# Gated cross attention with a mixture of experts: the first operands packed into two arrays, the keys and values ahead of x, and new instruction orders

## The chip, the cores and the metric

The kernel runs on the 8 cores of one Trainium2 chip. Each core works on 4 of the 32 batch elements with its own copy of all weights; the cores exchange nothing. The metric is the device time in microseconds of the slowest core; lower is better.

## What is computed

One layer: layer norm of x, cross attention of 16 heads (16 wide) onto 77 context rows, a gated residual, a second layer norm, and a feed-forward part of one shared expert and 8 routed experts, of which each token takes the best two. Cut to what matters:

```python
def reference(x, ctx_512, g_xattn, g_ffn, ...):      # x 32x256x256, ctx_512 32x77x128
    x = x + tanh(g_xattn[0]) * xattn(layernorm(x), ctx_512, ctx_512, Wq, bq, Wk, bk, Wv, bv, Wo, bo)
    x = x + tanh(g_ffn[0]) * ffn(layernorm(x), router, experts_gate, ..., shared_down)

def xattn(q, k, v, ...):
    qh, kh, vh = heads(q @ Wq + bq), heads(k @ Wk + bk), heads(v @ Wv + bv)
    attn = softmax(qh @ kh.T / 4)
    return merge(attn @ vh) @ Wo + bo

def ffn(x, ...):
    shared = (silu(x @ shared_gate) * (x @ shared_up)) @ shared_down
    coef = top2(softmax(x @ router))
    routed = sum(coef[e] * ((silu(x @ gate[e]) * (x @ up[e])) @ down[e]) for e in range(8))
    return routed + shared
```

## The kernel before

Everything stays in SBUF for the whole run, and the kernel is written engine by engine: each engine has a list of small steps (Python functions such as `keys(0)` or `norm(1)`) that it runs in exactly the written order, and each step waits for counting semaphores. There is no scheduler; the lists at the end of each engine's block are the order of the work.

The arguments of a step are the batch element (0 to 3 of the core) and a part of it. For one batch element:

- `norm_stats`, `inv_std1`, `norm` (VectorE, GpSimd, ScalarE) normalise the 256 rows of x into `xh`; `turn_x` (TensorE, line 320) transposes them into `ps_a`, `x_out` (VectorE) copies them out, and `queries` (line 336) multiplies them with the query weights. `queries_hi` and `queries_lo` add the bias and split the result in two parts.
- `keys` (line 344) and `values` (line 354) multiply the context of all four batch elements with the key and value weights, once. `keys_hi`, `keys_lo`, `values_out` copy the results out; `keys_spread` (GpSimd) spreads the keys over a block-diagonal tile, and twelve DMAs on SP (`spread_values`) do so with the values.
- `scores` (line 365) has 8 steps per batch element; each is followed by `maxima` (VectorE) and `exps` (ScalarE). `turn_p`, `probs_out`, `attend`, `normalise`, `turn_o`, `attended_out`, `out_proj`, `residual` finish the attention.
- `norm2_stats`, `inv_std2`, `norm2`, `turn_x2`, `x2_hi`, `x2_lo` normalise again; `route`, `top2`, `route_exp`, `coefs`, `turn_coefs`, `coefs_out` find the coefficients of the experts, which go through DRAM to all partitions.
- `gate_up` (line 466) has 10 chunks of hidden units per batch element, and `gate_tanh`, `gate`, `hidden`, `weighted`, `hidden_hi`, `hidden_lo` lead to `down` (line 490); `add_up` and `store` end it.

The work of different batch elements is interleaved by hand. Until the first operands arrive, TensorE multiplies a tile of zeros, `nought`, with itself (`keep_warm`, line 328; called fillers here). That tile is written by VectorE in `invariants()`, with three small tiles of constants; `invariants()` is called from inside `norm_stats(0)`, ahead of its wait for x:

```python
            def norm_stats(b):
                if b == 0:
                    invariants()
                dve.wait_ge(l_x[b], 16)
```

All transfers are issued by SP in the order of its block: x of batch 0, the constants (an identity, a mask, biases, gains), the context, the key, value and query weights, then the rest. `bv_spread` (VectorE, line 866) spreads the value bias from the constants over rows that `bias_through_wo` (TensorE, line 307) multiplies with the output weights.

Of the kernel before, what the change touches and what calls it, by code (L numbers as in the profile page):

```python
# [20 lines left out]
P = 128  # L21
# [53 lines left out]
def build(nc, x, ctx_in, consts_in, bo_in, wq_in, wk_in, wv_in, wo_in, wr_in, wg_in, wu_in, wd_in, out):  # L75
    with ExitStack() as ctx:
# [10 lines left out]
        consts = sb("consts", [P, CS_W])  # L87
        ident = consts[:, 0:P]
        key_mask = consts[:, CS_MASK:CS_MASK + HG]
        iota = consts[:, CS_IOTA:CS_IOTA + E]  # L90
        bq = consts[:, CS_BQ:CS_BQ + KD]
        bv = consts[:, CS_BV:CS_BV + KD]
        gains = sb("gains", [P, 3])
        bk = consts[:, CS_BK:CS_BK + QG]
# [8 lines left out]
        wq = sb("wq", [P, KD, D])  # L103
        wk = sb("wk", [P, QG, P])
        wv = sb("wv", [P, D])
# [17 lines left out]
        cT = sb("cT", [P, B, LK])  # L123
# [55 lines left out]
        (l_consts, l_bo, l_wq, l_wk, l_wv, l_wo, l_wr) = sems("l_consts l_bo l_wq l_wk l_wv l_wo l_wr")  # L179
        l_x = sems("l_x0 l_x1 l_x2 l_x3")  # L180
        l_c, l_v = sems("l_c l_v")
# [48 lines left out]
        def _(sp):  # L230
# [66 lines left out]
        def _(pe):  # L297
# [42 lines left out]
            def keys(g):  # L340

                pe.wait_ge(l_c, 16)
                pe.wait_ge(l_wk, 16)
                mm((ps_gu if g // 2 else ps_s)[:, g % 2, 0:B * LK], wk[:, g], cT[:].rearrange("p b k -> p (b k)"),  # L344
                   start=True, stop=True).then_inc(a_k, 1)

            def values(h):

                pe.wait_ge(l_c, 16)
                if h == 0:  # L350
                    pe.wait_ge(l_wv, 16)
                bank = ps_c if h else ps_b
                for b in range(2 * h, 2 * h + 2):
                    last = mm(bank[0:LK, (b % 2) * D:(b % 2 + 1) * D], cT[:, b], wv[:], start=True, stop=True)
# [142 lines left out]

            keep_warm(42); keys(0); keys(1); keys(2); turn_x(0); values(0); values(1); queries(0); keys(3)
            scores(0, 0); scores(0, 1); bias_through_wo(); scores(0, 2); scores(0, 3); turn_p(0, 0, 0); turn_x(1)
            scores(0, 4); turn_p(0, 0, 1); scores(0, 5); turn_p(0, 0, 2); queries(1); scores(0, 6); scores(0, 7)  # L500
            attend(0, 0); scores(1, 0); turn_p(0, 1, 0); turn_p(0, 1, 1); turn_p(0, 1, 2); scores(1, 1)
            attend(0, 1); scores(1, 2); turn_o(0); scores(1, 3); out_proj(0); scores(1, 4); turn_p(1, 0, 0)
            scores(1, 5); turn_p(1, 0, 1); turn_p(1, 0, 2); attend(1, 0); turn_x2(0); scores(1, 6); scores(1, 7)
            turn_p(1, 1, 0); gate_up(0, 0); gate_up(0, 1); turn_p(1, 1, 1); turn_p(1, 1, 2); route(0)
            gate_up(0, 2); attend(1, 1); turn_coefs(0); down(0, 0); turn_x(2); gate_up(0, 3); queries(2)
            turn_o(1); gate_up(0, 4); scores(2, 0); scores(2, 1); out_proj(1); scores(2, 2); down(0, 1)
            gate_up(0, 5); scores(2, 3); scores(2, 4); turn_p(2, 0, 0); gate_up(0, 6); down(0, 2); turn_p(2, 0, 1)
            scores(2, 5); turn_p(2, 0, 2); down(0, 3); gate_up(0, 7); down(0, 4); turn_x2(1); gate_up(0, 8)
            gate_up(0, 9); route(1); scores(2, 6); down(0, 5); scores(2, 7); down(0, 6); attend(2, 0)
            turn_coefs(1); down(0, 7); turn_p(2, 1, 0); turn_x(3); gate_up(1, 0); queries(3); turn_p(2, 1, 1)  # L510
            down(0, 8); turn_p(2, 1, 2); gate_up(1, 1); scores(3, 0); scores(3, 1); down(0, 9); gate_up(1, 2)
            scores(3, 2); gate_up(1, 3); attend(2, 1); gate_up(1, 4); turn_o(2); down(1, 0); gate_up(1, 5)
            scores(3, 3); turn_p(3, 0, 0); down(1, 1); out_proj(2); scores(3, 4); scores(3, 5); down(1, 2)
            turn_p(3, 0, 1); turn_p(3, 0, 2); gate_up(1, 6); down(1, 3); scores(3, 6); gate_up(1, 7); scores(3, 7)
            turn_x2(2); turn_p(3, 1, 0); down(1, 4); down(1, 5); attend(3, 0); gate_up(1, 8); route(2)
            turn_p(3, 1, 1); turn_p(3, 1, 2); down(1, 6); gate_up(1, 9); gate_up(2, 0); attend(3, 1)
            turn_coefs(2); gate_up(2, 1); turn_o(3); down(1, 7); down(1, 8); out_proj(3); gate_up(2, 2)
            gate_up(2, 3); down(1, 9); gate_up(2, 4); down(2, 0); turn_x2(3); gate_up(2, 5); down(2, 1)
            gate_up(2, 6); gate_up(2, 7); route(3); down(2, 2); down(2, 3); gate_up(2, 8); gate_up(2, 9)
            turn_coefs(3); down(2, 4); down(2, 5); down(2, 6); gate_up(3, 0); down(2, 7); gate_up(3, 1)  # L520
            gate_up(3, 2); down(2, 8); down(2, 9); gate_up(3, 3); gate_up(3, 4); down(3, 0); gate_up(3, 5)
            down(3, 1); down(3, 2); gate_up(3, 6); gate_up(3, 7); down(3, 3); gate_up(3, 8); down(3, 4)
# [4 lines left out]
        def _(act):  # L527
# [36 lines left out]
            def queries_hi(b, g):  # L564
# [3 lines left out]
                if b == 0:  # L568
                    act.wait_ge(l_consts, 16)
# [478 lines left out]
```

## Time and profile before

| | |
|---|---|
| median of 3 runs | 177.41 us (177.01 to 191.09) |
| the profiled execution | 177.6 us |
| its span on the slowest core, from the first to the last instruction | 175.6 us |
| spans of the eight cores | 172.0 to 175.6 us |
| TensorE matmul busy | 163.1 us, 93% |
| ScalarE, VectorE, GpSimd busy | 99.9, 97.0, 110.8 us |

The profile is of one execution, and its page is of the slowest core. PE is TensorE's matmul, PEld its weight load, DVE is VectorE, ACT ScalarE, POOL GpSimd, SP the engine that issues the DMAs. Times count from the start of the span. An fp32 matmul of the code shows as two in the trace, a fp32r one as one.

### The profile page before, as it was taken

How to read it: one execution, taken by the hardware profiler on the slowest of the kernel's cores; microseconds unless marked ns; L12 is line 12 of the kernel's file. 1: busy time of each engine (PE TensorE's matmuls, PEld its weight loads, DVE VectorE, ACT ScalarE, POOL GpSimd, SP SyncE). 2: the span in 40 equal slices, each digit the busy share in tenths (PEclk: the TensorE clock that was granted, in tenths of full speed). 3: DMA queues.
4: the chain of work that ended last, by engine and by line, in shares of the span. 5: the costliest groups of instructions: out<-in, count | busy, mean ns of one | idle time of the engine just before them, and what ended most of it. 6: DMA issues, size and time to landing. Idle time of an engine off the chain costs nothing.

```text
span 175.6 us, 3693 instructions; the slowest of 8 cores (172.0 to 175.6 us)
## 1 busy us (share of the span) xinstructions
PE 163.1 (93%) x1238; PEld 153.6 (87%) x1238; DVE 97.0 (55%) x298; ACT 99.9 (57%) x298; POOL 110.8 (63%) x142
## 2 busy tenths in 40 slices
PE   7598788877999999999999999999999999999993
PEld 7466478756898998999999999999999999999993
DVE  2044868958559288258458527266646462364342
ACT  2235999998936397686565674943317425333440
POOL 8528254999994239997760984343617857688550
PEclk9999999999999999999999999999999999999999
DMA  5996117800000240000250100000061100710001
GB/s 91 252 296 232 40 33 231 301 36 0 0 4 0 49 196 2 6 2 0 32 213 0 60 0 4 2 0 4 2 241 30 33 0 2 243 52 7 4 0 60
DMA packets 6109, 12.11 MB, mean 69 GB/s; under 512 B 709, under 2 KB 3916, under 8 KB 5580
## 3 DMA queue, kind: packets, MB, share of 16 engines
q1 hardware_dynamic: 6092, 11.89, 21.5%
q8 instruction: 10, 0.16, 0.4%
q14 instruction: 7, 0.06, 0.1%
HBM read 10.47 MB, written 1.08 MB: 66 GB/s over the span
## 4 chain that ended last, share of the span: by engine, by line
PE 71%; ACT 8%; DMA 8%; DVE 7%; issue 3%; SPq 1%; POOL 0%; DVEq 0%; ACTq 0%; POOLq 0%
PE ps_gu L466 30%; PE ps_d L490 13%; PE ps_c L397 7%; ACT pr L585 4%; DMA ffn_whole<-coef_scratch 4%; PE ps_c L416 3%; DMA wk<-in_wk 3%; PE ps_s L365 3%; PE ps_c L384 2%; PE ps_a L336 2%; PE ps_s L490 2%; PE ps_b L384 2%; ACT qs L575 1%; PE ps_s L344 1%; DVE wg L858 1%
## 5 line engine op out<-in xcount | busy, mean ns | idle before, releaser
L972 POOL TENSOR_TENSOR h<-hf,h 128x256 fp32r<-128x256 f32 x38 | 27.8, 736 | 15.3 <-ACT h L638 15.0
L466 PE MATMUL ps_gu<-x2T,wg 128*128 128x256 f32 x240 | 36.5, 287 | 0.3 <-issue 0.3
L466 PE MATMUL ps_gu<-x2T,wu 128*128 128x256 f32 x240 | 35.3, 282 | 0.0
L585 ACT ACTIVATE pr<-ps_s,mx 128x77 f32<-128x77 f32 x128 | 30.8, 338 | 6.9 <-DVE mx L737 6.5
L466 PEld LDWEIGHTS ps_gu<-x2T,wg 128*128 128x128 f32 x240 | 31.4, 189 | 0.6 <-issue 0.5
L466 PEld LDWEIGHTS ps_gu<-x2T,wu 128*128 128x128 f32 x240 | 31.6, 188 | 0.0
L490 PE MATMUL ps_d<-wd,h 128*128 128x256 f32 x210 | 31.5, 286 | 0.0
L967 POOL TENSOR_TENSOR hf<-hf,ffn_whole 128x256 f32<-128x256 f32 x32 | 23.3, 736 | 9.4 <-DVE hf L838 6.4
L623 ACT ACTIVATE ffn_whole<-ps_gu 128x256 f32<-128x256 f32 x31 | 11.9, 385 | 29.6 <-PE ps_gu L466 29.6
L490 PEld LDWEIGHTS ps_d<-wd,h 128*128 128x128 f32 x210 | 27.6, 189 | 0.1
L950 POOL TENSOR_TENSOR kbd<-kt,consts 128x616 fp32r<-128x616 f32 x16 | 19.5, 1221 | 11.4 <-DVE kt L721 7.3
L830 DVE SCALAR_TENSOR_TENSOR ffn_whole<-ffn_whole,ps_gu 128x256 f32<-128x256 f32 x31 | 13.0, 420 | 21.1 <-ACT ffn_whole L623 21.0
L838 DVE TENSOR_TENSOR hf<-ps_gu,ffn_whole 128x256 f32<-128x256 f32 x40 | 16.9, 423 | 11.6 <-POOL ffn_whole L959 9.8
L397 PE MATMUL ps_c<-vbd,pT 128*128 128x136 f32 (+1 forms) x160 | 20.1, 279 | 1.5 <-DVE pT L747 1.5
L397 PEld LDWEIGHTS ps_c<-vbd,pT 128*128 128x128 f32 (+1 forms) x160 | 19.2, 189 | 2.0 <-DVE pT L747 2.0
L638 ACT CAST h<-hf 128x256 fp32r<-128x256 f32 x40 | 16.0, 404 | 5.7 <-PE ps_s L490 2.4
L737 DVE TENSOR_REDUCE mx<-ps_s 128x4 f32<-128x308 f32 x32 | 15.1, 473 | 7.4 <-PE ps_s L365 6.9
L365 PE MATMUL ps_s<-kbd,qs 128*128 128x308 f32 x64 | 15.6, 336 | 2.3 <-ACT pr L585 1.5
L959 POOL TENSOR_TENSOR ffn_whole<-ffn_whole 128x256 f32<-128x256 f32 x9 | 6.6, 730 | 13.1 <-ACT ffn_whole L628 12.9
L365 PEld LDWEIGHTS ps_s<-kbd,qs 128*128 128x128 f32 x64 | 9.8, 189 | 4.9 <-DVE qs L730 3.1
L730 DVE SCALAR_TENSOR_TENSOR qs<-ps_a,consts,qs 64x256 fp32r<-64x256 f32 x16 | 7.7, 483 | 6.8 <-ACT qs L575 6.3
L575 ACT ACTIVATE qs<-ps_a,consts 64x256 fp32r<-64x256 f32 x16 | 7.5, 468 | 3.6 <-PE ps_a L336 3.3
(110 smaller groups left out, 243.9 us busy)
## 6 DMA issues: line engine op xcount, KB each, us to landing
ffn_whole<-coef_scratch SPq DMA_DIRECT2D x4, 1024.0 KB, 5.5
ffn_whole<-in_wg SPq DMA_DIRECT2D x2, 640.0 KB, 8.0
ffn_whole<-in_wu SPq DMA_DIRECT2D x2, 640.0 KB, 9.3
ffn_whole<-in_wd SPq DMA_DIRECT2D x2, 640.0 KB, 10.1
x<-in_x SPq DMA_DIRECT2D x4, 256.0 KB, 3.1
out<-x SPq DMA_DIRECT2D x3, 256.0 KB, 2.2
wk<-in_wk SPq DMA_DIRECT2D x1, 256.0 KB, 5.4
wq<-in_wq SPq DMA_DIRECT2D x1, 256.0 KB, 5.5
```

The lines of the kernel that those rows point to most:

```text
L365: last = mm(ps_s[:, s % 2, 0:HALF], qs[:, g, t * P:(t + 1) * P], kbd[:, n, g], start=(n == 0), stop=(n == 1))
L397: last = mm(ps_c[:, m * VW:(m + 1) * VW], pT[0:rows, t, at], vbd[0:rows, i, :, m, b], start=(i == 0), stop=(i == NB - 1))
L466: last = mm(ps_gu[:, n_ch % 2, at:at + S], w2[:, w, k, c * P:(c + 1) * P], x2T[:, b % 2, a, k], start=(n == 0), stop=(n == 3 * KD - 1))
L490: last = mm(d_cols(b, t), h2[:, n_ch % HBUF, a, t * P:(t + 1) * P], wd[:, w, column_of(b, m)], start=(m == 0 and n == 0 and (t == 0 or b = ...
L585: last = nc.scalar.activation(pr[:, t, m, at:at + LK], ps_s[:, s % 2, j * LK:(j + 1) * LK], ACT.Exp, bias=mx[:, s, j:j + 1])
L638: nc.scalar.copy(h2[:, n_ch % HBUF, 0], hf[:, n_ch % HBUF]).then_inc(f_hhi, 1)
L737: V.tensor_reduce(mx[:, s], ps_s[:, s % 2, 0:HALF].rearrange("p (j k) -> p j k", j=HPS), AX.X, ALU.max, negate=True).then_inc(a_mx, 1)
L830: V.scalar_tensor_tensor(sg[:, c], th[:, c], 1.0, ps_gu[:, c, 0:S], ALU.add, ALU.mult).then_inc(f_sg_dve, 1)
L838: V.tensor_tensor(hf[:, n_ch % HBUF], ps_gu[:, c, S:2 * S], sg[:, c], ALU.mult).then_inc(f_h, 1)
L950: G.tensor_tensor(kbd[:, :, g].rearrange("p n (j k) -> p n j k", j=HG), kt[:, b, :, g].unsqueeze(2).broadcast_to([P, 2, HG, LK]), key_mask ...
L967: G.tensor_tensor(v, v, coef_rows[b % 2][:, column_of(b, m) - NSH], ALU.mult).then_inc(f_hc, 1)
L972: G.tensor_tensor(h2[:, n_ch % HBUF, 1], hf[:, n_ch % HBUF], f32(h2[:, n_ch % HBUF, 0]), ALU.subtract).then_inc(f_hlo, 1)
```

## The change

Two arrays take the place of five. `front` (128 x 970 floats, 497 KB) holds the constants, the context and the key weights; it is the first transfer, ahead of x of batch 0. `wvq` (128 x 768 floats, 393 KB) holds the value and the query weights and is transferred behind x. What waited for the constants, the context or the key weights waits for `front`; what waited for the value or the query weights waits for `wvq`. The steps themselves stay as they are, but all four engines have new orders, and the 42 fillers become 28 ahead of `keys(0)` and 5 behind it.

```diff
-        consts = sb("consts", [P, CS_W])
-        ident = consts[:, 0:P]
+        front = sb("front", [P, CS_W + B * LK + QG * P])
+        consts = front[:, 0:CS_W]
+        ident = front[:, 0:P]
...
-        wq = sb("wq", [P, KD, D])
-        wk = sb("wk", [P, QG, P])
-        wv = sb("wv", [P, D])
+        wvq = sb("wvq", [P, (1 + KD) * D])
+        wv = wvq[:, 0:D]
+        wq = wvq[:, D:(1 + KD) * D].rearrange("p (k d) -> p k d", k=KD)
+        wk = front[:, CS_W + B * LK:CS_W + B * LK + QG * P].rearrange("p (g c) -> p g c", g=QG)
...
-        cT = sb("cT", [P, B, LK])
+        cT = front[:, CS_W:CS_W + B * LK].rearrange("p (b k) -> p b k", b=B)
...
+            sp.dma_start(front[:], front_in).then_inc(l_front, 16)
             load_batch(0)
-            sp.dma_start(consts[:], consts_in).then_inc(l_consts, 16)
-            sp.dma_start(cT[:].rearrange("p b k -> p (b k)"), ctx_in).then_inc(l_c, 16)
-            sp.dma_start(wk[:].rearrange("p g c -> p (g c)"), wk_in).then_inc(l_wk, 16)
-            sp.dma_start(wv[:], wv_in).then_inc(l_wv, 16)
-            sp.dma_start(wq[:], wq_in).then_inc(l_wq, 16)
+            sp.dma_start(wvq[:], wvq_in).then_inc(l_wvq, 16)
             sp.dma_start(bo_gained[:], bo_in).then_inc(l_bo, 16)
...
             def queries(b):
                 pe.wait_ge(a_xT, b + 1)
                 if b == 0:
-                    pe.wait_ge(l_wq, 16)
+                    pe.wait_ge(l_wvq, 16)
...
             def keys(g):
 
-                pe.wait_ge(l_c, 16)
-                pe.wait_ge(l_wk, 16)
+                pe.wait_ge(l_front, 16)
...
             def values(h):
 
-                pe.wait_ge(l_c, 16)
+                pe.wait_ge(l_front, 16)
                 if h == 0:
-                    pe.wait_ge(l_wv, 16)
+                    pe.wait_ge(l_wvq, 16)
...
             def bv_spread():
-                dve.wait_ge(l_consts, 16)
+                dve.wait_ge(l_front, 16)
                 V.tensor_copy(bv_rows, bv.unsqueeze(2).broadcast_to([P, KD, P])).then_inc(w_bvr, 1)
...
-            keep_warm(42); keys(0); keys(1); keys(2); turn_x(0); values(0); values(1); queries(0); keys(3)
+            keep_warm(28); keys(0); keep_warm(5); keys(1); keys(2); keys(3); values(0); values(1); turn_x(0)
...
-            norm_stats(0); keys_lo(0); bv_spread(); x_out(0); keys_lo(1); ones(); norm_stats(1); keys_lo(2)
+            ones(); bv_spread(); norm_stats(0); keys_lo(0); keys_lo(1); x_out(0); norm_stats(1); keys_lo(2)
```

Three places of the new orders follow; `consts` in a row of before and `front` in a row of the change name the same identity, biases and masks.

VectorE from its first instruction: `nought` is the zero tile, `on<-consts` or `on<-front` is `bv_spread`, `vn` at line 862 or 860 is `ones`, BN_STATS begins x's statistics. Before:

```order
L693 MEMSET nought 128x64
L694 MEMSET eps 128x2
L695 MEMSET half_neg 128x2
L696 MEMSET minus 128x2
L706 BN_STATS stats<-x 128x6 x2
L708 MEMSET spare 128x1
L710 BN_AGGR mv<-stats 128x2 x2
```

The change:

```order
L860 MEMSET vn 77x64
L864 COPY on<-front 128x256
L691 MEMSET nought 128x64
L692 MEMSET eps 128x2
L693 MEMSET half_neg 128x2
L694 MEMSET minus 128x2
L704 BN_STATS stats<-x 128x6 x2
L706 MEMSET spare 128x1
```

`ones` and `bv_spread` moved ahead of the four memsets of `invariants()`.

TensorE from its first instruction to the first scores (`ps_s<-kbd,qs`). Before:

```order
L328 MATMUL ps_d<-nought 128x128 x42
L344 MATMUL ps_s<-cT,wk 128x308 x2
L344 MATMUL ps_gu<-cT,wk 128x308
L320 MATMUL ps_a<-consts,xh 128x128 x4
L354 MATMUL ps_b<-wv,cT 77x256 x2
L354 MATMUL ps_c<-wv,cT 77x256 x2
L336 MATMUL ps_a<-xT,wq 128x256 x4
L344 MATMUL ps_gu<-cT,wk 128x308
L365 MATMUL ps_s<-kbd,qs 128x308 x4
L307 MATMUL ps_gu<-wo,on 128x256 x2
```

The change (`ps_s<-front` and `ps_gu<-front` are the keys, `ps_b` and `ps_c<-wvq,front` the values):

```order
L327 MATMUL ps_d<-nought 128x128 x28
L342 MATMUL ps_s<-front 128x308
L327 MATMUL ps_d<-nought 128x128 x5
L342 MATMUL ps_s<-front 128x308
L342 MATMUL ps_gu<-front 128x308 x2
L352 MATMUL ps_b<-wvq,front 77x256 x2
L352 MATMUL ps_c<-wvq,front 77x256 x2
L319 MATMUL ps_a<-front,xh 128x128 x4
L335 MATMUL ps_a<-xT,wvq 128x256 x4
L306 MATMUL ps_gu<-wo,on 128x256 x2
L363 MATMUL ps_s<-kbd,qs 128x308 x8
```

All keys and values now stand ahead of the turning of x, and the bias product ahead of the scores.

ScalarE around the copy of x2 that the first gate and up products need (`x2T<-ps_a`); `pr` are the exponentials, `pT<-ps_b` is `probs_out`, `xh` is `norm(2)`, `ffn_whole<-ps_gu` is `gate_tanh`. Before, with `norm(2)` further up:

```order
L648 CAST wu<-ffn_whole 128x2x640
L585 ACTIVATE pr<-ps_s,mx 128x77 x4
L560 ACTIVATE x2h<-x,shift,rstd 128x256 x2
L585 ACTIVATE pr<-ps_s,mx 128x77 x4
L606 CAST x2T<-ps_a 128x512
L585 ACTIVATE pr<-ps_s,mx 128x77 x8
L594 COPY pT<-ps_b 128x512
L623 ACTIVATE ffn_whole<-ps_gu 128x256 x3
```

The change:

```order
L583 ACTIVATE pr<-ps_s,mx 128x77 x4
L646 CAST wu<-ffn_whole 128x2x640
L650 CAST wr<-wr_whole 128x2x8
L583 ACTIVATE pr<-ps_s,mx 128x77 x4
L558 ACTIVATE x2h<-x,shift,rstd 128x256 x2
L583 ACTIVATE pr<-ps_s,mx 128x77 x4
L604 CAST x2T<-ps_a 128x512
L592 COPY pT<-ps_b 128x512
L621 ACTIVATE ffn_whole<-ps_gu 128x256 x2
L608 ACTIVATE ex<-ex 128x16
L549 ACTIVATE xh<-x,shift,rstd 128x256 x2
```

All exponentials of batch element 1 stand ahead of the copy of x2, and `norm(2)` behind the routing.

## Rows read from the trace of the kernel before

**Rows 1.** Cores view: span and mean granted clock of two of the eight cores
```profile
core 1: 172.0 us, clock 1.000
...
core 3: 175.6 us, clock 1.000
```

**Rows 2.** Timeline of TensorE, core 3: start, duration, what, idle before and releaser
```profile
0.99 4.66 PE L328 MATMUL ps_d<-nought 128*128 128x128 bf16 x42 [0.99 <-DVE nought L693]
7.69 2.39 PE L344 MATMUL ps_s<-cT,wk 128*128 128x308 f32 x4 [2.04 <-DMA wk<-in_wk]
9.88 1.24 PE L344 MATMUL ps_gu<-cT,wk 128*128 128x308 f32 x2
...
11.76 1.91 PE L354 MATMUL ps_b<-wv,cT 128*77 128x256 f32 x4
...
14.40 1.89 PE L336 MATMUL ps_a<-xT,wq 128*128 128x256 f32 x8
...
17.36 1.14 PE L365 MATMUL ps_s<-kbd,qs 128*128 128x308 f32 x4 [0.55 <-DVE qs L730]
```

**Rows 3.** The same of core 1
```profile
7.46 1.27 PE L344 MATMUL ps_s<-cT,wk 128*128 128x308 f32 x4 [1.83 <-DMA wk<-in_wk]
8.57 0.68 PE L344 MATMUL ps_gu<-cT,wk 128*128 128x308 f32 x2
9.09 0.60 PE L320 MATMUL ps_a<-consts,xh 128*128 128x128 f32 x4
9.53 1.03 PE L354 MATMUL ps_b<-wv,cT 128*77 128x256 f32 x4
...
11.26 1.89 PE L336 MATMUL ps_a<-xT,wq 128*128 128x256 f32 x8
...
14.22 1.15 PE L365 MATMUL ps_s<-kbd,qs 128*128 128x308 f32 x4 [0.55 <-DVE qs L730]
```

**Rows 4.** Timeline of TensorE from 43 us: two rows of core 3, one of core 1
```profile
47.32 0.95 PE L466 MATMUL ps_gu<-x2T,wg 128*128 128x256 f32 x6 [0.32 <-issue]
...
50.27 0.60 PE L384 MATMUL ps_c<-consts,pr 128*128 128x128 f32 x4
...
44.20 0.95 PE L466 MATMUL ps_gu<-x2T,wg 128*128 128x256 f32 x6 [0.31 <-issue]
```

**Rows 5.** Windows of core 3: length, busy (instructions) PE, PEld, DVE, ACT, POOL, clock, DMA
```profile
47.32:172.40 125.08, 124.42 (x1009) 122.33 (x1010) 69.28 (x222) 65.60 (x204) 78.05 (x108) 1.00 0.12 42
```

**Rows 6.** The same columns for core 0, a stretch of the start
```profile
7.84:10.90 3.06, 3.06 (x6) 2.05 (x7) 0.74 (x2) 1.14 (x3) 0.48 (x1) 0.52 0.95 286
```

**Rows 7.** Timeline of core 3, VectorE's rows up to 13 us
```profile
0.82 0.11 DVE L693 MEMSET nought<- 128x64 uint32 x1 [0.82 <-PEq L1040]
...
3.49 0.75 DVE L706 BATCH_NORM_STATS2 stats<-x 128x6 f32<-128x256 f32 x2 [2.53 <-DMA x<-in_x]
...
10.11 0.28 DVE L866 COPY on<-consts 128x256 f32<-128x256 f32 x1
...
12.01 0.69 DVE L717 COPY xT<-ps_a 128x512 f32<-128x512 f32 x1 [1.61 <-PE ps_a L320]
```

**Rows 8.** Timeline of SP on core 3: the issues of x and of the context
```profile
0.74 0.44 SPq L232 DMA_DIRECT2D x<-in_x  x1
...
1.73 0.43 SPq L250 DMA_DIRECT2D cT<-in_ctx  x1
```

**Rows 9.** Windows of core 3 (last columns: clock, DMA share, GB/s)
```profile
2.50:3.00 0.50, 0.50 (x8) 0.50 (x7) 0.00 (x0) 0.00 (x0) 0.50 (x1) 1.00 1.05 368
```

**Rows 10.** DMA issues: form, KB each, median us from issue to landing
```profile
cT<-in_ctx SPq DMA_DIRECT2D x1, 154.0 KB, 4.2
```

**Rows 11.** Timeline of ScalarE on core 3
```profile
17.64 0.52 ACT L542 ACTIVATE kt<-ps_gu,consts 128x308 fp32r<-128x308 f32 x1
...
36.34 1.10 ACT L551 ACTIVATE xh<-x,shift,rstd 128x256 f32<-128x256 f32 x2
...
44.98 0.98 ACT L585 ACTIVATE pr<-ps_s,mx 128x77 f32<-128x77 f32 x4
```

More of the change, by code:

```diff
@@ L503, in _ @@
[L503 to L512, printed above, removed]
@@ new lines, in _ @@
+            queries(0); bias_through_wo(); scores(0, 0); scores(0, 1); scores(0, 2); scores(0, 3); turn_x(1)
+            turn_p(0, 0, 0); scores(0, 4); turn_p(0, 0, 1); scores(0, 5); turn_p(0, 0, 2); queries(1)
+            scores(0, 6); scores(0, 7); attend(0, 0); scores(1, 0); turn_p(0, 1, 0); turn_p(0, 1, 1)
+            turn_p(0, 1, 2); scores(1, 1); scores(1, 2); attend(0, 1); scores(1, 3); scores(1, 4); turn_o(0)
+            out_proj(0); scores(1, 5); turn_p(1, 0, 0); scores(1, 6); turn_p(1, 0, 1); turn_p(1, 0, 2)
@@ new lines, in _ @@
+            scores(1, 7); attend(1, 0); turn_x2(0); turn_p(1, 1, 0); turn_p(1, 1, 1); turn_p(1, 1, 2)
+            gate_up(0, 0); route(0); gate_up(0, 1); attend(1, 1); turn_coefs(0); gate_up(0, 2); turn_x(2)
+            down(0, 0); gate_up(0, 3); queries(2); turn_o(1); gate_up(0, 4); scores(2, 0); scores(2, 1)
+            down(0, 1); gate_up(0, 5); scores(2, 2); out_proj(1); gate_up(0, 6); down(0, 2); scores(2, 3)
+            turn_p(2, 0, 0); down(0, 3); gate_up(0, 7); scores(2, 4); gate_up(0, 8); turn_p(2, 0, 1); scores(2, 5)
@@ new lines, in _ @@
+            norm_stats(2); residual(0); maxima(1, 5); norm2_stats(0); probs_out(1, 0, 1); probs_out(1, 0, 2)
+            maxima(1, 6); maxima(1, 7); normalise(1, 0); x2_lo(0); probs_out(1, 1, 1); probs_out(1, 1, 2)
+            gate(0, 0); hidden(0, 0); top2(0); coefs(0); gate(0, 1); norm_stats(3); normalise(1, 1); hidden(0, 1)
+            x_out(2); gate(0, 2); hidden(0, 2); queries_lo(2, 0); queries_lo(2, 1); hidden(0, 3); queries_lo(2, 2)
+            gain_half(); maxima(2, 0); queries_lo(2, 3); gate(0, 4); hidden(0, 4); gate(0, 5); maxima(2, 1)
@@ new lines, in _ @@
+            hidden(1, 3); probs_out(2, 1, 1); queries_lo(3, 3); probs_out(2, 1, 2); gate(1, 4); hidden(1, 4)
+            maxima(3, 2); normalise(2, 1); maxima(3, 3); gate(1, 5); hidden(1, 5); maxima(3, 4); residual(2)
+            maxima(3, 5); norm2_stats(2); hidden(1, 6); probs_out(3, 0, 1); maxima(3, 6); probs_out(3, 0, 2)
+            gate(1, 7); maxima(3, 7); hidden(1, 7); x2_lo(2); normalise(3, 0); probs_out(3, 1, 1)
+            probs_out(3, 1, 2); top2(2); coefs(2); gate(1, 8); hidden(1, 8); normalise(3, 1); hidden(1, 9)
@@ L908, in _ @@
+            hidden(3, 5); gate(3, 6); hidden(3, 6); gate(3, 7); hidden(3, 7); gate(3, 8); hidden(3, 8); gate(3, 9)
+            hidden(3, 9); hidden_lo(3, 8); hidden_lo(3, 9); add_up(3, 0); add_up(3, 1)
         @block.gpsimd
@@ L1036 @@
     x, context = np.asarray(x), np.asarray(ctx_512)
-    own = [{"x": np.ascontiguousarray(x[c * B:(c + 1) * B]), "ctx": np.ascontiguousarray(context[c * B:(c + 1) * B].reshape(B * LK, DC).T),
-            **every_core} for c in range(NCORES)]
+    own = []
+    for c in range(NCORES):
+        context_t = context[c * B:(c + 1) * B].reshape(B * LK, DC).T
+        own.append({"x": np.ascontiguousarray(x[c * B:(c + 1) * B]),
+                    "front": np.concatenate([consts, context_t, wk], axis=1).astype(np.float32), **every_core})
     nc = bacc.Bacc("TRN2", target_bir_lowering=False, num_devices=NCORES)
```

197 lines of the change are left out of this document (92 added, 105 removed).

## The prediction

> **What bounds the kernel now.** I read the spans of the cores first [rows 1]: they differ by 3.6 us, from 172.0 on core 1 to 175.6 on core 3, though all eight run the same program. The slowest core is the time: the profiled execution took 177.6 us for a span of 175.6, so 2.0 us lie around the span; the median of the runs is 177.41, and my sum is made against 177.6.
>
> Then TensorE's timeline on these two cores. The first scores, scores(0,0), start at 17.36 on core 3 and at 14.22 on core 1 [rows 2, 3]. The first gate and up products start at 47.32 and 44.20, 29.96 and 29.98 later [rows 4]. From there to the end of the span it is 128.3 and 127.8. So the difference between the cores is made before scores(0,0); what follows takes the same time on both. Of 47.32 to 172.40 TensorE is busy for 124.42 of 125.08 [rows 5]: after the first gate product nothing is to be won but by starting it earlier. Whoever moves scores(0,0) by 1 us moves the time by 1 us.
>
> Why core 3 is late: its 42 fillers ran from 0.99 to 5.65 (111 ns each), it idled 2.04 until the key weights landed, and the first two key products took 7.69 to 9.88, 2.19 us. On core 1 they took 7.46 to 8.57, 1.11 us [rows 2, 3]. That is the two clock levels: core 3 went on at half pace, core 1 at full pace. On core 0 the granted clock of such a stretch stands in the record, 0.52, near the 1.2 GHz level [rows 6]; on core 3 the record shows 1.00 and only the durations tell.
>
> **The change part by part.**
>
> *The start of VectorE, which the diff hardly shows.* The zero tile of the fillers is written by the first call of norm_stats. Before, that memset ran at 0.82 and TensorE began at 0.99 [rows 2, 7]. Now the spreading of the value bias, which waits for the whole front array, stands ahead of it. So not one filler runs before front has landed at some time F. Then come the copy (0.28), the memset (0.11) and the hand-over (0.06 from 0.93 to 0.99) [rows 2, 7]: with a little for waking, TensorE begins at F + 0.5. Queued behind the waiting copy are also the constants that GpSimd's inverse root needs and x's statistics. They are not late: x lands after front in any case.
>
> *F.* No row shows a transfer of front's kind (128 x 970 floats, 497 KB). From below: x, 262 KB, first in the queue and issued at 0.74, was used at 3.49 [rows 7, 8]. Front can't be earlier. With the other 235 KB at the best rate, 368 GB/s [rows 9], it is 3.49 + 0.64 = 4.13. From above: x, the constants and the context, the first three transfers, are together 497 KB too, and the context was issued at 1.73 and landed 4.2 later, at 5.93 [rows 8, 10]. I take F = 4.4, near the first, as front is one transfer at the head like x and does not wait for three issues. For the range: 3.5 to 5.9.
>
> The Trainium skill, "DMA: Bandwidth & Descriptors", section "Anatomy of one DMA", gives for one transfer (fitted on GpSimd's path) some 2.0 us plus its bytes at 436 GB/s. By that rule front would land at 0.74 + 3.1 = 3.9, an estimate, and the time be 0.5 us lower. For x it gives 2.6 against the 2.75 of the rows, but for the context 2.4 against 4.2, so the trace bears it out only at the head of the queue.
>
> *From F to scores(0,0).* 28 fillers at 111 ns [rows 2] are 3.1 us: F + 3.6. They start cold, as those of core 3 did through all 42. Then one key product, five fillers, three key products. Slow they cost 1.1, 0.55 and 3.3 us; fast 0.55, 0.28 and 1.6 [rows 2, 3]. I take the first product, the fillers and the second product slow and the rest fast: 1.1 + 0.55 + 1.1 + 1.05 = 3.8, since TensorE now works without the gap of 2 us that core 3 had. That is F + 7.4. The values at the pace of core 1, 9.53 to 11.26, 1.73: F + 9.1. The turning of x, 9.09 to 9.53, 0.44 [rows 3]. The copy of turned x, 0.69 with 0.26 of waits around it, now has no product beside it, as the values stand ahead of the turning and no more behind it: 0.95 [rows 7]. From the first query product to scores(0,0) it is 2.96 on both cores (14.40 to 17.36, 11.26 to 14.22) [rows 2, 3], and the bias product fits into its last 1.2. The sum: F + 9.1 + 0.44 + 0.95 + 2.96 = F + 13.45, at F = 4.4 that is 17.9 against 17.36.
>
> x is not what ends last: landed at about 5.4 it is normalised before the second pair of values is done, as ScalarE reaches norm(0) after the third key product, at some 12, needs 1.1, and the turning starts at 13.5. The value and query weights are third in the queue; on core 1 both had been used without a wait by 11.26 [rows 3], before F + 7.4 = 11.8.
>
> What else bounds this term: all fast after the fillers saves 1.4; the last two key products and the first values slow as on core 3 (1.91 against 1.03 of one pair [rows 2, 3]) add 1.1 + 0.9 = 2.0.
>
> The Trainium skill, "TensorE: Matmul & The Clock Gate", section "Part 1: The HAM clock gate", has it that the array starts at half rate and that activity releases it. The trace agrees: core 3's 42 fillers stay at 111 ns. By that rule fillers that begin 3.9 us later are also released later, which speaks against this change.
>
> *From scores(0,0) to the first gate product, 29.96.* ScalarE is the fullest engine here, so its moves count. The normalisation of batch 2 goes behind the routing's exponentials: -1.10. The fourth key copy goes ahead of the queries: -0.52. The last two exponentials of batch 1 now stand ahead of the copy of x2 that the gate product needs: +1.96, two of 0.98 [rows 11]. The turning of the last probabilities, which waits for one more ScalarE copy behind x2, precedes the gate product too: +0.3, an estimate from the 0.6 of such a turning [rows 4], half of it hidden. Together 30.6. GpSimd takes the inverse root of batch 2 between weight splits; nobody waits, as norm(2) comes later. The early issue of the spread values (SP waits for the value copies) is off the path.
>
> *From the first gate product to the end, 128.3.* One turning of probabilities has been done already: -0.6 [rows 4]. The same products follow in another order, and TensorE is full [rows 5]: I cost the other moves at nothing, with a bound of 0.7 on either side, the 0.66 that it idles now and as much again. The cover is products that are ready; were it gone, each wait would cost its length. 127.7.
>
> The sum: 17.9 + 30.6 + 127.7 = 176.2, and with 2.0 around it 178.2. What the transfers give is eaten by the fillers, which now wait for the transfer that they were to cover.
>
> **The rivals.**
>
> *A, the clock comes early and the middle is smoother:* no gap in TensorE's work lets every core run its keys fast, -1.4, and the middle loses 0.7. For it: core 1 does so after fillers and a gap of 1.8 us. Against: core 3 did not, and the slowest of eight decides. 176.1.
>
> *B, the change does what it says,* with the fillers at 1 us as before: keys from F = 4.4, slow at first (4.0 with the fillers between), values to 10.2, scores at 14.6. That is 3.3 less than 17.9: 174.9. For it: only the list of TensorE. Against: the order on VectorE.
>
> *C, front lands as late as the context did,* at 5.9, or the clock stays low into the values: +1.5, or +2.0, or both, 179.7 to 181.7; I take 180.0. For it: 497 KB had landed at 5.93 in the trace, and the rate fell after x. Against: that was three transfers with short rows. It is slower than before from F = 3.8 on with my other terms, and by over 2% from F = 7.2, or from 5.2 with the slow clock.
>
> **How the numbers follow.** My forecast (176.9 to 179.2) gets 0.50, A 0.25, B 0.04, C 0.21. The range from 175.6 to 180.7 takes in half of the spread of A and C. 2% of 177.41 is 3.55 us, about what a measurement of this kernel tells from no change: 173.9 and 181.0. Faster by that needs B or a lucky A: 0.06. Slower needs both halves of C: 0.09. The rest, 0.85, is no change, as cases of both signs lie within it.
>
> **What would show each step right or wrong.** On VectorE the copy on<-front comes first, at 4 to 5 us, and the memset of the zero tile behind it; fillers at 1 us would make the main step wrong (B). Then keys at about 8, scores(0,0) between 16.5 and 19 on all cores with less spread, the gate product some 30.6 later, and 127.7 from it to the end. Front before 4 or after 5.5 would make F wrong; key products of 0.55 on all cores would be A. A wait of TensorE over 1 us after the first gate product would make the last term wrong.

## Result and the profile after

The changed kernel takes 194.95 us (median of six runs, 194.42 to 195.83) against 177.53 us for the kernel before, a ratio of 1.103 with an interval of 1.097 to 1.109: slower, and far outside the predicted range. In each of the six runs at least one pair of neighbouring cores, (0,1), (2,3), (4,5) or (6,7), ran most of its span at a granted clock of 0.81; of the kernel before this happened in 4 of 64 runs (one of them, of 191.09 us, is known by its time alone). The ratios here and below leave out slow runs, those with such a pair above all, and where a kernel had a pair in every run they stand on its runs in which both dies had one.

The cores view of the changed kernel (its profiled execution took 194.42 us) answers to [rows 1]:

```profile
core 0: 192.4 us, clock 0.837
core 1: 192.0 us, clock 0.837
core 2: 175.3 us, clock 0.990
core 3: 175.0 us, clock 0.990
core 4: 173.6 us, clock 1.000
core 5: 176.2 us, clock 0.981
core 6: 174.4 us, clock 0.990
core 7: 175.7 us, clock 0.990
```

Two cores are late, by 16 us, and the clock column marks the same two. The other six end at 173.6 to 176.2. My sum was 176.2 for the slowest core: what went wrong is not in their rows, but in the clock of the two.

The page of the changed kernel (core 0), its span cut into 40 slices of 4.8 us, with the clock in tenths:

```profile
PE   0789599989999999999999999999999999999994
...
PEclk9998768888888888888888888888888888889999
```

TensorE is as full as before, but from the fourth slice almost to the end it is granted eight tenths (the 7 and the 6 hold a stretch at 0.50, from 23 to 26 us). Windows of core 0, then of core 4 (length, busy and number of instructions of PE, PEld, DVE, ACT and POOL, then clock, DMA share, GB/s); the stretch from 50.74 on answers to [rows 5]:

```profile
9.00:13.00 4.00, 4.00 (x21) 2.83 (x21) 1.08 (x2) 2.90 (x7) 2.87 (x4) 1.00 0.91 270
14.00:15.00 1.00, 0.30 (x1) 0.31 (x2) 1.00 (x3) 0.47 (x2) 0.00 (x0) 0.81 0.95 356
...
50.74:170.00 119.26, 119.26 (x847) 117.29 (x846) 59.51 (x204) 58.44 (x182) 69.45 (x94) 0.81 0.12 41
...
50.74:170.00 119.26, 119.14 (x969) 116.94 (x968) 65.79 (x211) 64.11 (x198) 77.53 (x106) 1.00 0.13 43
```

Both cores are busy in all of the 119.26 us, and core 0 gets 847 products through where core 4 gets 969. The busy share doesn't show this; the count and the clock do. The clock falls on core 0 between 13 and 14, behind four us of keys and values without a pause. It does not stay down as long as the work lasts. Two later windows of core 0, before and after the slice in which it rises:

```profile
172.00:174.00 2.00, 2.00 (x17) 2.00 (x17) 1.53 (x4) 0.12 (x1) 0.74 (x1) 0.81 0.00 0
176.00:178.00 2.00, 2.00 (x19) 2.00 (x18) 0.85 (x2) 0.69 (x2) 0.94 (x3) 1.00 0.00 0
```

TensorE is full in both, and for another 10 us and more behind them.

The start of TensorE on core 4, a core that kept its clock, answers to [rows 2, 3]:

```profile
5.64 3.17 PE L327 MATMUL ps_d<-nought 128*128 128x128 bf16 x28 [5.64 <-DVE nought L691]
8.60 1.24 PE L342 MATMUL ps_s<-front 128*128 128x308 f32 x2
...
11.57 1.02 PE L352 MATMUL ps_b<-wvq,front 128*77 128x256 f32 x4
...
13.30 0.60 PE L319 MATMUL ps_a<-front,xh 128*128 128x128 f32 x4
14.68 1.99 PE L335 MATMUL ps_a<-xT,wvq 128*128 128x256 f32 x8 [0.78 <-DVE xT L715]
...
17.75 1.07 PE L363 MATMUL ps_s<-kbd,qs 128*128 128x308 f32 x4 [0.21 <-DVE qs L728]
20.92 0.52 PE L363 MATMUL ps_s<-kbd,qs 128*128 128x308 f32 x2 [2.10 <-ACT pr L583]
```

The fillers begin at 5.64 instead of 0.99 and run into the keys without a gap, where core 3 of before idled 2.04 us. The last row has a wait of 2.10 us for the first exponentials; in the kernel before, the wait at this place was 0.78 on core 3, behind the bias product:

```profile
20.14 0.52 PE L365 MATMUL ps_s<-kbd,qs 128*128 128x308 f32 x2 [0.78 <-ACT pr L585]
```

The first gate products of core 4 and core 0 answer to [rows 4]:

```profile
46.94 0.96 PE L464 MATMUL ps_gu<-x2T,wg 128*128 128x256 f32 x6
...
50.74 1.06 PE L464 MATMUL ps_gu<-x2T,wg 128*128 128x256 f32 x6
```

From there to the end of the span it is 126.7 us on core 4 (173.6 - 46.94) and 141.7 on core 0 (192.4 - 50.74). VectorE's rows of core 4 and of core 3, and GpSimd's long memset of core 4, answer to [rows 7]:

```profile
4.20 1.32 DVE L864 COPY on<-front 128x256 f32<-128x256 f32 x1 [3.22 <-DMA front<-in_front]
5.47 0.11 DVE L691 MEMSET nought<- 128x64 uint32 x1
...
5.78 0.29 DVE L864 COPY on<-front 128x256 f32<-128x256 f32 x1 [4.81 <-DMA front<-in_front]
6.04 0.11 DVE L691 MEMSET nought<- 128x64 uint32 x1
...
0.74 4.63 POOL L939 MEMSET vbd<- 128x5440 f32 x1 [0.29 <-POOLq L1040]
```

The copy that begins at 4.20 lasts 1.32 us, the one that begins at 5.78 lasts 0.29. The difference is GpSimd's memset, which runs until 5.37 on every core. So four cores (1, 2, 4, 6), on which front landed at 3.96 to 4.23, all start their fillers at 5.64, and the other four within 0.6 behind them.

### The profile page after: what moved, and what is told of

Its sections match the earlier page's. It is cut to its first block, busy times and chain, and to the rows that moved or that the text cites. A ratio compares the mean times of both kernels' runs of the same rounds, so it can differ in the third digit from the quotient of the medians.

```text
span 192.4 us, 3668 instructions; the slowest of 8 cores (173.6 to 192.4 us)
## 1 busy us (share of the span) xinstructions
PE 179.1 (93%) x1229; PEld 170.6 (89%) x1229; DVE 95.4 (50%) x298; ACT 100.0 (52%) x298; POOL 110.0 (57%) x142
## 4 chain that ended last, share of the span: by engine, by line
PE 90%; DMA 2%; ACT 2%; DVE 2%; issue 1%; DVEq 0%
PE ps_gu L464 33%; PE ps_d L488 14%; PE ps_c L395 12%; PE ps_s L363 5%; PE ps_c L414 5%; PE ps_a L335 5%; PE ps_b L382 3%; DMA front<-in_front 2%; PE ps_c L382 2%; PE ps_d L327 2%; PE ps_s L488 2%; PE ps_b L404 1%; PE ps_a L319 1%; PE ps_a L426 1%; PE ps_a L442 1%
## 5 line engine op out<-in xcount | busy, mean ns | idle before, releaser
L464 PE MATMUL ps_gu<-x2T,wg 128*128 128x256 f32 x240 | 39.7, 307 | 0.0
L464 PE MATMUL ps_gu<-x2T,wu 128*128 128x256 f32 x240 | 38.3, 301 | 0.0
L464 PEld LDWEIGHTS ps_gu<-x2T,wg 128*128 128x128 f32 x240 | 35.2, 217 | 0.2
L464 PEld LDWEIGHTS ps_gu<-x2T,wu 128*128 128x128 f32 x240 | 34.9, 216 | 0.0
L488 PE MATMUL ps_d<-wd,h 128*128 128x256 f32 x210 | 34.8, 308 | 0.0
L488 PEld LDWEIGHTS ps_d<-wd,h 128*128 128x128 f32 x210 | 30.6, 216 | 0.2
L948 POOL TENSOR_TENSOR kbd<-kt,front 128x616 fp32r<-128x616 f32 x16 | 19.3, 1222 | 8.3 <-PE ps_s L363 7.1
L395 PE MATMUL ps_c<-vbd,pT 128*128 128x136 f32 (+1 forms) x160 | 23.8, 314 | 0.1
L395 PEld LDWEIGHTS ps_c<-vbd,pT 128*128 128x128 f32 (+1 forms) x160 | 22.9, 222 | 0.3 <-DVE pT L745 0.3
L728 DVE SCALAR_TENSOR_TENSOR qs<-ps_a,front,qs 64x256 fp32r<-64x256 f32 x16 | 7.7, 483 | 10.5 <-ACT qs L573 10.1
L573 ACT ACTIVATE qs<-ps_a,front 64x256 fp32r<-64x256 f32 x16 | 7.5, 469 | 9.9 <-PE ps_a L335 9.1
```

The costliest lines, as they stand in the source:

```text
L395: last = mm(ps_c[:, m * VW:(m + 1) * VW], pT[0:rows, t, at], vbd[0:rows, i, :, m, b], start=(i == 0), stop=(i == NB - 1))
L464: last = mm(ps_gu[:, n_ch % 2, at:at + S], w2[:, w, k, c * P:(c + 1) * P], x2T[:, b % 2, a, k], start=(n == 0), stop=(n == 3 * KD - 1))
L488: last = mm(d_cols(b, t), h2[:, n_ch % HBUF, a, t * P:(t + 1) * P], wd[:, w, column_of(b, m)], start=(m == 0 and n == 0 and (t == 0 or b = ...
L948: G.tensor_tensor(kbd[:, :, g].rearrange("p n (j k) -> p n j k", j=HG), kt[:, b, :, g].unsqueeze(2).broadcast_to([P, 2, HG, LK]), key_mask ...
```

## The experiments

Twelve kernels ran. "Pairs at 0.81" counts the runs in which at least one pair of cores had that clock. The medians are of all runs; those of e2 took 177.1 to 177.6 us without such a pair and 192.0 to 192.5 with one. The ratios are to runs of the kernel before taken together with it.

| run | first fillers | first keys, by core | pairs at 0.81 | median us | ratio (interval) |
|---|---|---|---|---|---|
| changed kernel | 5.64 to 6.20 | 8.56 to 9.11 | 6 of 6 | 194.95 | 1.103 (1.097 to 1.109) |
| e1_fillers_early | 0.99 | 4.16 to 6.47 | 1 of 7 | 176.47 | 0.991 (0.987 to 0.994) |
| e2_fillers_late | 5.64 | 8.60 to 8.61 | 3 of 6 | 184.76 | 0.997 (0.994 to 1.001) |
| e4_arrays_alone | 0.99 | 4.83 to 6.30 | 0 of 6 | 178.16 | 1.001 (0.998 to 1.005) |
| e5_orders_alone | 5.64 | 8.60 to 8.62 | 7 of 7 | 194.86 | none |
| e6_no_fillers | none | 4.10 to 5.92 | 0 of 4 | 176.23 | 0.993 (0.990 to 0.995) |
| e7_fillers_to_the_keys | 0.99 | 7.82 to 9.45 | 1 of 10 | 177.73 | 0.998 (0.996 to 1.001) |
| e8_fillers_at_landing | 4.20 to 6.24 | 7.16 to 9.20 | 1 of 10 | 178.48 | 1.003 (1.001 to 1.006) |
| e9_norm1_behind_exps | 0.99 | 4.16 to 5.51 | 0 of 6 | 175.12 | 0.987 (0.983 to 0.991) |
| e10_fillers_in_step | 5.61 to 5.62 | 8.52 to 8.58 | 6 of 6 | 194.94 | 1.095 (1.087 to 1.103) |
| e11_keys_in_step | none | 7.49 to 7.64 | 2 of 10 | 178.56 | 1.003 (1.000 to 1.006) |
| e12_fillers_in_waits | 0.99 | 4.24 to 6.61 | 0 of 6 | 175.05 | 0.984 (0.978 to 0.990) |
| e13_full_clock_in_step | 0.99 | 9.80 to 9.81 | 6 of 6 | 195.23 | 1.100 (1.096 to 1.105) |

e5 gave no ratio; the kernel before took 178.06 beside it. First fillers and keys are from the profiled execution.

**Which part of the change.** For the first four runs theory 1 was that the late fillers bring the 0.81, theory 2 that the other new orders do, theory 3 that the one wide transfer does.

e1, on VectorE's list, with the same call taken out of norm_stats:

```diff
-            ones(); bv_spread(); norm_stats(0); keys_lo(0); keys_lo(1); x_out(0); norm_stats(1); keys_lo(2)
+            invariants(); ones(); bv_spread(); norm_stats(0); keys_lo(0); keys_lo(1); x_out(0); norm_stats(1); keys_lo(2)
```

> The changed kernel with the zero tile and the three constant tiles written first on VectorE, ahead of the spreading of the value bias; nothing else differs. Theory 1 (the granted clock of 0.81 comes from fillers that start late on all cores at once and run straight into the keys): fillers at 1 us, keys at about 4.4, no core at 0.81, some 175 us. Theory 2 (it comes from the new orders behind the start): 0.81 on some cores as before the edit, some 192 to 194 us. Theory 3 (it comes from the one wide transfer and the early, dense keys and values): also 192 to 194 us.

e2, the kernel before with the copy ahead (and 28 fillers instead of 42):

```diff
-            norm_stats(0); keys_lo(0); bv_spread(); x_out(0); keys_lo(1); ones(); norm_stats(1); keys_lo(2)
+            bv_spread(); norm_stats(0); keys_lo(0); x_out(0); keys_lo(1); ones(); norm_stats(1); keys_lo(2)
```

> The kernel before with the spreading of the value bias ahead of the zero tile, so that the fillers wait for the constants, and with 28 fillers as in the change; all transfers and other orders as before. Theory 1: granted clock 0.81 on some cores, 190 to 195 us. Theories 2 and 3: clock near 1, about 178 to 179 us, as scores(0,0) comes some 1 us later.

e4 is the changed kernel with the four lists of before, e5 the kernel before with the four lists of the changed one (each a swap of the lists and nothing else).

> The two arrays and the order of transfers of the change with all four lists of the kernel before (42 fillers, which start at 1 us). Theory 3: granted clock 0.81 on some cores, 190 to 195 us. Theories 1 and 2: clock near 1; front lands at 4.2, the keys follow the fillers at 5.7 without a gap, scores(0,0) at about 14 on all cores, some 175 us.

> All four lists of the change with the arrays and transfers of the kernel before. The spreading of the value bias still stands ahead of the zero tile, so the fillers start at about 5.6. Theories 1 and 2: granted clock 0.81 on some cores, 190 to 195 us. Theory 3: clock near 1, some 178 us.

The new arrays and transfers alone cost and give nothing (1.001, 178.16 us where I had expected some 175): the keys come earlier, but TensorE then waits for x (3.50 us on core 0, 0.97 on core 1). Theory 3 falls. The orders alone have the whole loss, in 7 of 7 runs, and with the zero tile back at the front of VectorE's list it is gone but for one run of seven, all other moves kept. Theory 2 of these four falls: one call in another place decides. But e2 shows that lateness is not the whole of it: with the fillers just as late, half of the runs keep their clock.

**What about the late fillers.** In e2 and e5 the copy waits for GpSimd's memset on all cores. VectorE's rows of e2 on cores 3 and 1:

```profile
3.76 1.75 DVE L866 COPY on<-consts 128x256 f32<-128x256 f32 x1 [3.76 <-DMA consts<-in_consts]
5.47 0.11 DVE L693 MEMSET nought<- 128x64 uint32 x1
...
4.84 0.67 DVE L866 COPY on<-consts 128x256 f32<-128x256 f32 x1 [4.84 <-DMA consts<-in_consts]
5.47 0.11 DVE L693 MEMSET nought<- 128x64 uint32 x1
```

Whenever the copy begins, it ends at 5.51, and all eight cores begin their fillers at 5.64. That gave another theory, theory 2 of all later expectations and rival 1 of e7 and e8: it is the cores in step that count. e8 separates it from theory 1: the fillers late, but each core's at its own landing. Against e1:

```diff
-            invariants(); ones(); bv_spread(); norm_stats(0); keys_lo(0); keys_lo(1); x_out(0); norm_stats(1); keys_lo(2)
+            dve.wait_ge(l_front, 16)
+            invariants(); ones(); bv_spread(); norm_stats(0); keys_lo(0); keys_lo(1); x_out(0); norm_stats(1); keys_lo(2)
```

> The changed kernel with the zero tile written as soon as front has landed, ahead of the copy that GpSimd's long memset holds up until 5.4: the fillers begin late, as in the changed kernel, but each core's at its own landing, spread over 4.5 to 6.6 and not all at 5.6. Theory 1 (late fillers): 0.81 on at least one pair of cores in most runs, 194 to 196. Rival 1 (cores in step): 0.81 in fewer than half of the runs, the others 176 to 179 (first scores at 16.5 to 19.5).

VectorE's timeline of e8, on core 0 and on core 7:

```profile
4.03 0.11 DVE L691 MEMSET nought<- 128x64 uint32 x1 [4.03 <-DMA front<-in_front]
...
6.07 0.11 DVE L691 MEMSET nought<- 128x64 uint32 x1 [6.07 <-DMA front<-in_front]
```

The landings lie 2 us apart, and now the fillers do too. 0.81 in 1 of 10 runs: theory 1, as I had put it, falls. e10 changes the one wait, so that the cores are in step again without the copy:

```diff
-            dve.wait_ge(l_front, 16)
+            dve.wait_ge(w_vzero, 1)
```

> As e8_fillers_at_landing, but the zero tile is written as soon as GpSimd's long memset is done (5.4 on every core), whatever front does: the fillers begin at 5.6 on all eight cores within 0.1, without the copy ahead of them that held them together in the changed kernel. Theory 2 (it is the cores in step that brings the granted clock of 0.81: all leave the half clock together while they run the keys): 0.81 on at least one pair of cores in most runs, 194 to 196. Rival (in the changed kernel it was something else than the step, as e8 also changed the order of copy and memset): 0.81 in few runs, as in e8, 176 to 179.

6 of 6. Its windows of cores 4 and 6 (columns as above):

```profile
9.00:13.00 4.00, 4.00 (x21) 2.72 (x21) 1.08 (x2) 3.08 (x7) 3.26 (x6) 1.00 0.99 256
14.00:15.00 1.00, 0.46 (x2) 0.42 (x3) 1.00 (x3) 0.29 (x1) 0.00 (x0) 0.81 0.96 335
...
9.00:13.00 4.00, 4.00 (x21) 2.71 (x21) 1.08 (x2) 3.05 (x7) 3.35 (x6) 1.00 0.96 267
14.00:15.00 1.00, 0.49 (x2) 0.47 (x3) 1.00 (x3) 0.32 (x1) 0.00 (x0) 1.00 1.03 338
```

Up to 13 us the two cores did the same, product for product; one was then granted 0.81 and the other 1.00. So a core's own rows do not tell whether it is hit. The rows of the two cores of a pair, taken together, say more. In the four profiled executions that had such pairs (the changed kernel, e5, e10, e13) the second values (`ps_c`) begin 0.00 to 0.52 us apart on the two cores of each of the seven pairs that were hit, and 0.54 to 1.73 apart in eight of the nine that were not; the ninth, (6,7) of e10, had 0.29. In e13, described below, all eight cores begin their keys at 9.80 or 9.81, but core 1 falls to the half clock and is late with its values. Core 0, then core 1:

```profile
13.19 1.03 PE L352 MATMUL ps_c<-wvq,front 128*77 128x256 f32 x4
...
14.86 1.03 PE L352 MATMUL ps_c<-wvq,front 128*77 128x256 f32 x4
```

This pair alone kept its clock; the other six cores, within 0.01 of their partners, all ran at 0.81. It is not enough by itself: pairs of e2, e6 and e7 that were 0.02, 0.08 and 0.24 apart kept their clock. I read this from the traces afterwards; no run moved one core of a pair alone.

**Whether the fillers matter.** Four runs change the head of TensorE's list. e6 takes the fillers away:

```diff
-            keep_warm(28); keys(0); keep_warm(5); keys(1); keys(2); keys(3); values(0); values(1); turn_x(0)
+            keys(0); keys(1); keys(2); keys(3); values(0); values(1); turn_x(0)
```

e7 is e1 with `keep_warm(100)` for `keep_warm(28)`. e11 is e6, and e13 is e7 with 84 fillers, in both of which the keys wait for more memsets of GpSimd behind the long one (three parts of h2, then hf; in e13 pT as well):

```diff
+            pe.wait_ge(w_vzero, 5); keys(0); keys(1); keys(2); keys(3); values(0); values(1); turn_x(0)
...
+            for c in range(3):
+                G.memset(h2[:, c].bitcast(F32), 0.0).then_inc(w_vzero, 1)
+            G.memset(hf[:], 0.0).then_inc(w_vzero, 1)
```

> The changed kernel without its fillers: the 28 and the five products on zeros are left out, nothing else. Theory 1 (the late fillers, which run straight into the keys on every core, bring the granted clock of 0.81): no pair of cores at 0.81; the keys begin cold where front lands, at 4.4 to 6.5, the first scores at 15 to 18.5, span of the slowest core 174 to 177, time 176 to 179. Rival (any cold start of TensorE that runs on without a gap from some 5 us brings it, fillers or not): 0.81 on at least one pair of cores in most runs, from about 4 us after the first full-rate product on, 194 to 196.

> The zero tile first on VectorE, and 100 fillers instead of 28: they begin at 0.99, are at full pace from about 5 and end at some 8.7, so the keys begin at the same time on all cores and no earlier than in the changed kernel, but TensorE is at full clock by then. Theory 1 (the late beginning of the fillers is what counts): clock 1.00, first scores at 16.5 to 18.5 on all cores, span 173 to 176, time 175 to 178. Rival 1 (all cores beginning the same dense work in step is what counts, whenever the fillers began): 0.81 on at least one pair of cores in most runs, 194 to 196.

> As e6_no_fillers (no filler at all), but the first key product waits until GpSimd has also zeroed two buffers behind its long memset, at 6.8 to 7.8 on every core, when front has landed everywhere: the keys begin cold and in step. Theory 2 (in step is enough, with or without fillers): 0.81 on at least one pair of cores in most runs, 195 to 198. Rival (it takes fillers and step together, or less time between the rise of the clock and the next pause): 0.81 in fewer than half of the runs, the others at 178 to 181 (first scores at 17.5 to 19).

> The zero tile first, 84 fillers from 0.99 to some 7 to 8.6 (at full pace from about 5), and the first key product waits for GpSimd's zeroing of three more buffers, at 8.7 to 9.1 on every core: the keys begin in step, at full clock. Theory 2a (it is enough that all cores begin the keys and values in step): 0.81 on at least one pair of cores in most runs, 194 to 197. Theory 2b (the cores must be in step while they still run at the half clock, so that the rise falls into the keys): 0.81 in at most one or two runs, the others at 177 to 180, first scores at 17.5 to 18.5.

Without fillers (e6) the kernel is no slower than with early ones (e1): 0.993 against 0.991. e7 did not separate the theories, as its fillers ended 1.6 us apart and not together as expected. But e13 beside e7 does: the same products, at full clock when the keys begin, begun 1.6 us apart in e7 (1 of 10) and within 0.01 in e13 (6 of 6). e13 also has a pause of 1.1 to 2.7 us ahead of its keys, which e7 has not; the pair of e13 that kept its clock had that pause too, and e8 against e10 has no such difference. TensorE's windows of core 2 of e13 (PE, clock, DMA share, GB/s):

```profile
13.00:14.00 1.00, 1.00 (x6) 1.00 0.94 297
14.00:15.00 1.00, 0.66 (x5) 0.90 0.82 312
15.00:16.00 1.00, 0.56 (x2) 0.81 0.59 246
```

So neither late fillers nor a cold start of the keys are needed; theory 2a held and 2b fell. Whether it happens without any filler stays open: e11 is the miss of theory 2, in step but cold, only 2 of 10. Its key products stay at half pace until 10 to 12, each core changing at a time of its own (the last two keys took 1.63 us on core 2, 2.26 on core 0), so the second values begin between 12.17 and 13.60, and the turning of x is near. e2, with 3 of 6, has waits between keys and values where e5 has none. Both fit the view that it takes a common stretch of keys and values at full clock, but that is argued; no run tested it.

**The 2.1 us wait, and a better version.** e9 is e1 with ScalarE's normalisation of batch 1 back behind the first exponentials; e12 is e9 with fillers in TensorE's waits:

```diff
-            queries_hi(0, 0); queries_hi(0, 1); norm(1); queries_hi(0, 2); queries_hi(0, 3); exps(0, 0)
-            exps(0, 1); exps(0, 2); exps(0, 3); probs_out(0, 0); bias_gained_out(); exps(0, 4); exps(0, 5)
+            queries_hi(0, 0); queries_hi(0, 1); queries_hi(0, 2); queries_hi(0, 3); exps(0, 0)
+            exps(0, 1); norm(1); exps(0, 2); exps(0, 3); probs_out(0, 0); bias_gained_out(); exps(0, 4); exps(0, 5)
```

```diff
-            queries(0); bias_through_wo(); scores(0, 0); scores(0, 1); scores(0, 2); scores(0, 3); turn_x(1)
+            keep_warm(12); queries(0); bias_through_wo(); scores(0, 0); scores(0, 1); keep_warm(18); scores(0, 2); keep_warm(5); scores(0, 3); turn_x(1)
```

> The zero tile first on VectorE (as in e1_fillers_early) and ScalarE's normalisation of batch 1 back behind the first two exponentials. Theory: in e1 the wait of 2.1 us ahead of scores(0,2) comes from that normalisation, which stands ahead of the exponentials, and the half clock of 3 to 7 us behind it comes from that wait. Here the wait is 1.1 or less, the stretch at 0.50 is shorter or gone, the span 1 to 2 us less than in e1 (169 to 172), the time 173.5 to 176. Rival: the wait moves to the turning of batch 1, which needs the normalisation, and nothing is won: 175.5 to 177.

> e9_norm1_behind_exps with fillers in TensorE's waits: 12 ahead of the first queries, 18 and 5 ahead of the third and fourth scores. Theory: the 3.4 us at the half clock that e9 still has from about 19.6 on come from these waits; with fillers in them the clock stays at 1.00, some 1.7 us of half pace go, less 0.3 by which fillers overrun the waits: span of the slowest core 170.5 to 172.5, time 173 to 175 against 175.1. Rival: ScalarE's exponentials are what this stretch waits for, so that nothing is won: 174.7 to 176.

The third scores on core 0 of e1, then of e9:

```profile
17.43 1.72 PE L363 MATMUL ps_s<-kbd,qs 128*128 128x308 f32 x4 [2.10 <-ACT pr L583]
```

```profile
18.17 0.52 PE L363 MATMUL ps_s<-kbd,qs 128*128 128x308 f32 x2 [1.14 <-DVE qs L726]
```

The wait fell by 0.96, about one normalisation, as expected, and now ends with VectorE's part of the queries. e9 took 175.12, e1 176.47, but their ratios (0.987 and 0.991) have intervals that overlap, so the gain of this move alone is not shown. TensorE's windows behind that wait, on core 0 of e9 and on core 1 of e12:

```profile
20.00:21.00 1.00, 1.00 (x5) 0.50 0.19 51
21.00:22.00 1.00, 1.00 (x7) 0.50 0.13 33
```

```profile
18.00:19.00 1.00, 0.64 (x4) 1.00 0.04 10
19.00:20.00 1.00, 1.00 (x10) 1.00 0.23 60
```

The stretch at 0.50, the 1.2 GHz level, is gone. The time is not told apart from e9's: the intervals overlap, and the two slowest cores of e12's profiled execution are those on which the keys began last (6.61 and 6.46). Both versions take less than the kernel before, by 1.3% and 1.6% with intervals below 1, and far less than the changed one.

## Why the prediction was wrong

- *The start of VectorE:* right. The copy stands first, the zero tile behind it, the fillers begin 4.65 us later, and rival B did not come. The size of one term was off: I took the copy at 0.28 from [rows 7], where GpSimd was idle as it began; beside GpSimd's memset it took up to 1.55. That term puts the fillers at 5.64, where I had 4.9, and it also lines up four of the cores. The Trainium skill, "SBUF — State Buffer", section "Who interferes with whom", says that a VectorE copy in a two-port mode and GpSimd lock each other out for a whole instruction. The trace agrees, though no row shows the mode of this copy: in e2, copies that begin between 3.76 and 4.84 end at 5.51, just after GpSimd's memset, while a VectorE memset beside it takes 0.11.
- *F:* taken 4.4, measured 4.20 on core 4, 3.96 to 5.78 over the cores. That is within the range of 3.5 to 5.9, but by the sign that I gave, before 4 or after 5.5, F was wrong on four cores (3.96, and 5.60 to 5.78). The Trainium skill's 3.9 was near the earliest core alone.
- *From F to scores(0,0):* 13.45 predicted, 13.55 on core 4 (4.20 to 17.75). That is luck, as two misses cancel: the keys began 0.80 later behind F than I had it (8.60, by the copy), and took 2.97 with the fillers among them (8.60 to 11.57) where I had 3.8. All cores lie at 17.40 to 19.13.
- *To the first gate product:* 30.6 predicted, 29.2 on core 4 and 31.0 on core 5, where the clock was at 0.50 from 21 to 27. I missed that batch 1's normalisation now stands ahead of the exponentials that scores(0,2) waits for: e9 against e1.
- *From the gate product to the end:* 127.7 predicted, 126.7 on core 4, 141.7 on core 0. This is the step that failed. "I cost the other moves at nothing, with a bound of 0.7 on either side" took the clock of 1.00 in [rows 5] as given. It was not a property of the stretch: it depended on how the keys and values of different cores fell together at 9 to 14 us. On core 0, at 0.81, the same products take 15 us more, and the part before them 3.4 more (32.6 from scores(0,0) to the gate product against 29.2; some of that is a stretch at 0.50, as on core 5). The sign that I gave for this term, a wait of TensorE over 1 us, could not show it: core 0 was busy in all of its 119.26 us.
- *The rivals:* none had the clock falling, so no case of mine was near 195. Of the cores that kept their clock the slowest, core 5, took 176.2, and my sum was 176.2. That they meet is luck in part: on core 5 the terms were off by 0.6, 0.4 and -1.0.

The Trainium skill, "TensorE: Matmul & The Clock Gate", section "Part 1: The HAM clock gate", states a peak-current limit that takes a whole die to 13/16 of 2.4 GHz once a third core on it starts dense products, and holds it while the load lasts. The runs agree with the level, 0.81, and with neither the condition nor the end; what is measured decides. Eight cores with full TensorEs keep 0.96 or more as a mean in 55 of the 58 runs of the kernel before whose clocks are on record, and in the changed kernel single pairs are hit while the other pair of the die runs the same products at 1.00. And on all 14 cores at 0.81 in the four profiled executions the clock is back at 1.00 between 173 and 175 us, with TensorE still full. What measures the cores of a pair together, why a stretch of a few us decides over the next 160, and what ends it, no run here shows. Shown is what switches it: whether the cores begin the keys and values in step (e10 against e8, one wait apart).

## What to carry to other kernels

When a change delays the first work of an engine, ask what releases it on each core: a transfer spreads the cores, an instruction of fixed length lines them up, and TensorEs that go into dense products together may pay for it almost to the end, as two to eight of them did here. Read the granted clock and the number of products per stretch for every core before explaining a slower kernel by its order; busy shares were the same at 0.81 and at 1.00. And in an order written as a list, look for the cheap call (a 0.11 us memset) that has come to stand behind a wait.

## What was not expected of the hardware

- A granted clock of 0.81 on pairs of neighbouring cores, from between 13 and 15 us to between 173 and 175 us, in 25 of 25 runs of the four kernels that brought full-clock keys and values in step or nearly so (the changed kernel, e5, e10, e13), against 3 of 49 in the seven with spread starts (e1, e4, e6 to e9, e12). e2 (3 of 6) and e11 (2 of 10), in step but with waits or cold, lie between. On such a core a stretch that took 126.7 us takes 141.7.
- The two cores of each of the seven hit pairs in the profiled executions were close in time (second values 0.00 to 0.52 us apart), and the one pair of e13 with a late core was spared.
- A VectorE copy of 128x256 took 0.29 us alone and up to 1.75 beside a GpSimd memset, ending with it whenever it began.
